# Feed-forward layer of a transformer block in two row halves and two unit blocks, with seven products for eight in its first product too

### Which function is being tuned?

```python
x = x + attn0(xn) + ffn0(xn)         # layer 0, unchanged here
xn = layernorm(x)                    # [2048, 1024] on each core
x = x + attn1(xn) + ffn1(xn)

def ffn1(x):
    Wq1 = clip(round(W1 / (mean(abs(W1)) + 1e-5)), -1, 1)    # [4096, 1024]
    Wq2 = clip(round(W2 / (mean(abs(W2)) + 1e-5)), -1, 1)    # [1024, 4096]
    h = relu(einsum('bsd,fd->bsf', x, Wq1) + b1)
    return einsum('bsf,df->bsd', h, Wq2) + b2
```

### What was edited?

The rows are taken in two halves of 1024 and the hidden units in two blocks of 2048. The order is (half 0, block 0), (0, 1), (1, 1), (1, 0), and each of these has a first and a second product. The first product uses the seven-product form in three of the four and the plain one in (0, 1). Sums of rows (`x_sum`), of weights (`Sums`, 64 of 128x1024) and of hidden values (`h_sum`, 64 of 128x1024) are made on VectorE. Some products add on to a PSUM bank that an engine has read in between: ScalarE copies it, or VectorE adds it in, and the next product goes on in the same bank. The weights of block 0 with their sums are stored to DRAM (`w1_d`, `w2_d`, 3.7 MB each) and loaded back for the last part. The weights of block 1 are loaded in the part (0, 0)'s second product (W1) and in (0, 1)'s first (W2), through four staging slots. Each result row is still read from `res_d` once and stored once.

```diff
+    w1_d = nc.dram_tensor("w1_d", [128, 28672], FP8, kind="Internal").ap()
+    w2_d = nc.dram_tensor("w2_d", [128, 28672], FP8, kind="Internal").ap()
...
+    stage = st_slot + [MC[:, :], b2r[:, :], slot4[4], slot4[5], Rf[2][:, 3072:4096]]
+    ch_g = [chan(f"g{k}") for k in range(9)]
+    stage_free = [None] * 9
+    order = [0, 1, 2, 3] * 4 + [0, 1, 2, 3, 6, 7] * 2 + [0, 1, 2, 3] + [4, 5, 3, 8] * 8
...
+    w1_rule = {"S1": ("A21", "+", "A22"), "S2": ("S1", "-", "A11"), "S4": ("A12", "-", "S2"),
+               "S3": ("A11", "-", "A21")}
+    w2_rule = {"T1": ("B12", "-", "B11"), "T2": ("B22", "-", "T1"), "T4": ("B21", "-", "T2"),
+               "T3": ("B22", "-", "B12")}
...
-    def ffn1(j, fc):
-        fb, f0 = fc // 8, (fc % 8) * 128
-        b = take()
-        prs = [(w1q(fb, dc, f0, 128), xn(dc, TS * j, TS)) for dc in range(8)]
-        prs[0] = prs[0] + (w1_tok[fb],)
-        tok = group(b, prs)
...
+    def ffn1(p, b, w1t, between):
+        def mm(bk, name, n, rhs, start, stop, *after):
+            return product(bk, [(w1_piece(name, k)[:, 128 * n:128 * n + 128], rhs[:, k, :], w1t(name, k))
+                                for k in range(4)], start, stop, *after)
+        def keep(n, i, bk, tok):
+            return act.do(lambda s: s.copy(tmp[n % 2][i], pb[bk][:, :]), tok, tmp_free[n % 2][i])
+        def plus(n, i, bk, tok, kept):
+            o = tmp[n % 2][i]
+            return dve.do(lambda v: v.tensor_tensor(o, pb[bk][:, :], o, ALU.add), tok, kept)
+        def xs(n):
+            return Xs[:, n - 1]
+        old = None
+        for n in range(9):
+            if n < 8:
+                X, Y, Z = take(), take(), take()
+                t_p1 = mm(X, "A11", n, x_blk(p, 0, 0), True, False)
+                k1 = keep(n, 0, X, t_p1)
+            if n:
+                oX, oY, o12, o2, oy = old
+                tmp_free[(n - 1) % 2][1] = relu(b, n - 1, 1, tmp[(n - 1) % 2][1], o12)
+                t_p7 = mm(oX, "S3", n - 1, xs(3), False, False, o2, xs_tok[p, 3])
+                o22 = plus(n - 1, 2, oX, t_p7, oy)
+                tmp_free[(n - 1) % 2][2] = relu(b, n + 7, 1, tmp[(n - 1) % 2][2], o22)
+            between(2 * n)
+            if n < 8:
+                t_p5 = mm(Y, "S1", n, xs(1), True, False, xs_tok[p, 1])
+                ky = keep(n, 2, Y, t_p5)
+                t_p2 = mm(Z, "A12", n, x_blk(p, 1, 0), True, True)
+                o11 = plus(n, 0, Z, t_p2, k1)
+                freed[Z] = o11
+                tmp_free[n % 2][0] = relu(b, n, 0, tmp[n % 2][0], o11)
+            if n:
+                t_p4 = mm(oX, "A22", n - 1, xs(4), False, True, o22, xs_tok[p, 4])
+                freed[oX] = relu(b, n + 7, 0, pb[oX][:, :], t_p4)
+            between(2 * n + 1)
+            if n < 8:
+                t_p6 = mm(X, "S2", n, xs(2), False, False, k1, xs_tok[p, 2])
+                k2 = keep(n, 1, X, t_p6)
+                t_p3 = mm(Y, "S4", n, x_blk(p, 1, 1), False, True, ky)
+                o12 = plus(n, 1, Y, t_p3, k2)
+                freed[Y] = o12
+                old = (X, Y, o12, k2, ky)
+        return t_p4
...
+        what = {"X1": (None, "B11"), "Z2": (None, "B21"), "Y5": ("S1", "T1"), "X6": ("S2", "T2"),
+                "X7": ("S3", "T3"), "Y3": ("S4", "B22"), "X4": (None, "T4")}
+        goes = {"X1": (0, 0), "Z2": (0, 0), "Y5": (1, 1), "X6": (0, 1), "X7": (1, 1), "Y3": (0, 1), "X4": (1, 0)}
+        nxt = {"Y5": "S1", "X6": "S2", "X7": "S3", "Y3": "S4"}
+        bank = {}
+        read = {}
+        cnt = {}
+        seq = [(0, k) for k in ("X1", "Z2", "Y5", "X6", "Y3", "X7")] + [(1, "X1"), (0, "X4")]
+        seq += [(1, k) for k in ("Y5", "X6", "Z2", "X7", "Y3", "X4")]
+        seq += [(u, k) for u in (2, 3) for k in ("X1", "Y5", "X6", "Z2", "X7", "Y3", "X4")]
+        for name in ("S1", "S2", "S3", "S4"):
+            h_sum(0, name)
...
-        gather(product("3", "12+22"), ("12", add), ("22", add))
-        gather(product("4", "21+11"), ("21", add), ("11", add))
-        gather(product("5", "22"), ("11", add), ("12", sub))
...
+            row, hf = goes[k]
+            c = 8 * p + 2 * u + row
+            y = yrow[c][:, 512 * hf:512 * hf + 512]
+            t = dve.do(lambda v, y=y, bk=bk: v.tensor_tensor(y, pb[bk][:, :], y, ALU.add),
+                       tok, y_done.get((c, hf), r_tok[c]))
+            y_done[c, hf] = read[u, k[0]] = t
+            if k in ("Z2", "Y3", "X4"):
+                freed[bk] = t
+            cnt[c, hf] = cnt.get((c, hf), 0) + 1
+            if last and cnt[c, hf] == (1 if (row, hf) == (1, 0) else 2):
+                store(c, hf, t)
+            if k in nxt and u < 3:
+                h_sum(u + 1, nxt[k])
+            between(s_n)
...
+    w1s[0].make(16)
+    def side(n):
+        w2s[0].make(1)
+    for c in range(8):
+        res_load(c)
+    e1 = ffn1(0, 0, w1s[0].at, side)
+    w2s[0].make(16)
+    t_last = w1s[0].tok["S3", 3]
+    stash_store(0, t_last)
+    stash_store(1, t_last)
+    stash_store(2, w2s[0].tok["T3", 3])
+    stash_store(3, w2s[0].tok["T3", 3])
+    w1v.load(4)
+    def side(n):
+        if n >= 4 and n % 2 == 0:
+            w1v.step(1 + (n % 4 == 0), e1, ss_tok[0], lag=1)
+    e2 = ffn2(0, 0, w2s[0].at, False, side)
+    w1v.step(16, e1, ss_tok[0], lag=1)
+    w1v.end(0, e1, ss_tok[0])
+    w2v.load(4)
+    def side(f):
+        w1s[1].make(2 if f < 4 else 1, e1, ss_tok[1])
+        if f < 8:
+            w2v.step(2, e2, ss_tok[2], lag=1)
+        if f == 8:
+            w2v.end(0, e2, ss_tok[2])
+        if f < 4:
+            x_sum(1, f + 1, e1)
+        w2s[1].make(2, e2, ss_tok[2], ss_tok[3])
+    w1s[1].todo, s3 = w1s[1].todo[:12], w1s[1].todo[12:]
+    e3 = ffn1_plain(0, 1, w1s[1].at, side)
+    w2s[1].make(16, e2, ss_tok[2], ss_tok[3])
+    w1s[1].todo += s3
+    def side(n):
+        if n >= 4:
+            w1s[1].make(1, e3)
+        if n in (7, 13, 20):
+            c = 8 + 2 * (7, 13, 20).index(n)
+            res_load(c)
+            res_load(c + 1)
+    e4 = ffn2(0, 1, w2s[1].at, True, side)
+    for c in range(8, NCH):
+        if r_tok[c] is None:
+            res_load(c)
+    e5 = ffn1(1, 1, w1s[1].at, nothing)
+    stash_load(0, e5)
+    stash_load(1, e5)
+    e6 = ffn2(1, 1, w2s[1].at, False, nothing)
+    stash_load(2, e6)
+    stash_load(3, e6)
+    e7 = ffn1(1, 0, lambda name, k: sl_tok[1 if name in ("S1", "S2", "S4") else 0], nothing)
+    e8 = ffn2(1, 0, lambda name, k: sl_tok[3 if name in ("T1", "T2", "T4") else 2], True, nothing)
+    sp.prog.append((tuple(t for o in out_tok[8:] for t in o), lambda e: None, None, 0))
```

More of the change, by code:

```diff
@@ L740, in pv1, with unit_place @@
         y_tok[c] = ch_ys[c % 6].dma(pool, bass.AP(res_d.tensor, c * 128 * D, [[D, 128], [1, D]]), buf, t)
[L743 to L753, removed]
+    stage = st_slot + [MC[:, :], b2r[:, :], slot4[4], slot4[5], Rf[2][:, 3072:4096]]
+    ch_g = [chan(f"g{k}") for k in range(9)]
+    stage_free = [None] * 9
+    order = [0, 1, 2, 3] * 4 + [0, 1, 2, 3, 6, 7] * 2 + [0, 1, 2, 3] + [4, 5, 3, 8] * 8
+    q_user = [None] * 9
     q_done = {}
     q_tok = {}
[L757 to L763, removed]
+    def unit_place(u):
+        n, blk = u % 16, u // 32
+        k, i = divmod(n, 4)
+        if u // 16 % 2 == 0:
+            h, dc = i // 2, k + 4 * (i % 2)
+            src = bass.AP(W1T.tensor, 128 * dc * DFF + 2048 * blk + 1024 * h, [[DFF, 128], [1, 1024]])
+            return src, R8[5][:, 8192 * h + 1024 * dc:8192 * h + 1024 * dc + 1024]
+        f = 2 * k + i % 2 + 8 * (i // 2)
+        return rows(W2T, 16 * blk + f), R8[0][:, 1024 * f:1024 * f + 1024]
     def unit_load(u):
@@ L769, in unit_load @@
             return False
[L770 to L775, removed]
+        q_tok[u] = ch_g[s].dma(sp, stage[s], unit_place(u)[0], *stage_free[s])
         q_user[s] = u
@@ L780, in unit_done, with __init__ @@
         q_done[u] = t
[L781 to L784, removed]
         stage_free[order[u]] = (t,)
     class Units:
-        def __init__(self, lo, hi, dst):
-            self.ld, self.nx, self.hi = lo, lo, hi
-            self.dst = dst
+        def __init__(self, lo):
+            self.ld, self.nx, self.hi = lo, lo, lo + 16
             self.open = []
@@ L802, in begin @@
             src = stage[order[u]]
-            t = act.do(lambda s: s.activation(src, src, AF.Relu, bias=c_q, scale=rq[:, u // 32:u // 32 + 1]),
+            t = act.do(lambda s: s.activation(src, src, AF.Relu, bias=c_q, scale=rq[:, u // 16 % 2:u // 16 % 2 + 1]),
                        q_tok[u], t_thr[0])
@@ L809, in end @@
                 u, t = self.open.pop(0)
-                dst, src = self.dst(u), stage[order[u]]
+                dst, src = unit_place(u)[1], stage[order[u]]
                 unit_done(u, dve.do(lambda v, dst=dst, src=src: v.tensor_scalar(
@@ L822, in step @@
                 self.load(6)
[L824 to L871, removed]
+    w1u, w2u, w1v, w2v = Units(0), Units(16), Units(32), Units(48)
+    w1k = R8[5].rearrange("p (q k c) -> p q k c", q=4, k=4)
```

(244 more changed lines are left out.)

### Where does the old version spend its time?

How to read it: one execution, slowest core, us unless ns; L and a number is a source line. 1 busy time by engine, 2 the same in 40 slices (tenths; PEclk the granted TensorE clock), 3 DMA queues, 4 the chain that set the end, 5 groups by cost and what they waited for, 6 DMA issues and landing times.

```text
span 995.2 us, 12929 instructions; the slowest of 8 cores (992.4 to 995.2 us)
## 1 busy us (share of the span) xinstructions
PE 972.0 (98%) x4656; PEld 446.1 (45%) x4656; DVE 429.5 (43%) x629; ACT 387.3 (39%) x609; POOL 113.3 (11%) x99
## 2 busy tenths in 40 slices
PE   4899999999999999999999999999999999999998
PEld 1344444434454445444444444444444444444443
DVE  0478105655144505544566599951035202620073
ACT  0556433414765584245338578102420133003300
POOL 3110000015300601350150000000000000000000
PEclk9999999999999999999999999999999999999999
DMA  9999914038888978254858795322002200110011
GB/s 130 190 214 223 163 56 149 15 90 257 220 249 253 260 231 289 68 119 146 247 152 252 241 309 188 114 96 74 1 1 85 85 1 1 64 64 1 1 43 42
DMA packets 58543, 133.90 MB, mean 135 GB/s; under 512 B 21458, under 2 KB 21842, under 8 KB 58482
## 3 DMA queue, kind: packets, MB, share of 16 engines
q1 hardware_dynamic: 46930, 103.56, 35.5%
q0 software_dynamic: 11264, 29.43, 13.3%
q10 hardware_dynamic: 288, 0.10, 0.0%
HBM read 124.75 MB, written 16.78 MB: 142 GB/s over the span
## 4 chain that ended last, share of the span: by engine, by line
PE 86%; DMA 8%; DVE 3%; issue 1%; POOL 1%; ACT 0%; SPq 0%; DVEq 0%; ACTq 0%; POOLq 0%
PE pb L232 74%; PE pb L683 11%; DMA XR<-x 2%; DMA R<-WoT 2%; DMA R<-kern 2%; DMA P<-Wd 1%; POOL R L82 1%; DVE xnat L299 1%; DVE R L535 0%; DVE col L288 0%; PE pb L542 0%; DVE R L536 0%; PE pb L310 0%; SPq L82 0%; DMA XN<-xnat 0%
## 5 line engine op out<-in xcount | busy, mean ns | idle before, releaser
L232 PE MATMUL pb<-XN,R 128*128 128x512 bf16 x1280 | 277.6, 379 | 0.0
L232 PEld LDWEIGHTS pb<-XN,R 128*128 128x128 fp8e4 (+1 forms) x1280 | 125.3, 98 | 151.0
L979 ACT ACTIVATE V<-pb,smallS 128x512 bf16<-128x512 f32 x128 | 87.4, 687 | 254.2 <-PE pb L232 254.2
L232 PE MATMUL pb<-R,XN 128*128 128x512 bf16 (+3 forms) x576 | 118.9, 361 | 0.6 <-ACT R L348 0.5
L232 PE MATMUL pb<-R,P 128*128 128x512 fp8e4 x512 | 111.8, 379 | 0.0
L1012 DVE TENSOR_TENSOR P<-V 128x2048 bf16<-128x2048 bf16 x32 | 38.0, 1217 | 167.9 <-ACT V L979 167.9
L1041 DVE TENSOR_TENSOR R<-pb,R 128x512 f32<-128x512 f32 x80 | 52.6, 686 | 81.3 <-PE pb L232 81.2
L232 PEld LDWEIGHTS pb<-R,XN 128*128 128x128 bf16 x576 | 53.8, 98 | 58.2 <-issue 4.3
L803 ACT ACTIVATE R<-R,col 128x1024 f32<-128x1024 f32 x52 | 63.8, 1243 | 38.6 <-DMA R<-W1T 21.9
L232 PEld LDWEIGHTS pb<-R,P 128*128 128x128 bf16 x512 | 50.1, 98 | 60.4
L589 ACT ACTIVATE R<-R 128x1024 f32<-128x1024 f32 x64 | 67.4, 1054 | 19.5 <-DMA R<-W1T 12.7
(11 more groups left out here) (105 smaller groups left out, 813.0 us busy)
## 6 DMA issues: line engine op xcount, KB each, us to landing
R<-W1T SPq DMA_DIRECT2D x64, 512.0 KB, 6.9
R<-W2T SPq DMA_DIRECT2D x52, 512.0 KB, 6.9
XR<-x SPq DMA_DIRECT2D x16, 512.0 KB, 8.8
R<-x POOLq DMA_DIRECT2D x16, 512.0 KB, 11.4
res_d<-R POOLq DMA_DIRECT2D x16, 512.0 KB, 9.7
R<-res_d SPq DMA_DIRECT2D x16, 512.0 KB, 5.2
out<-R SPq DMA_DIRECT2D x32, 256.0 KB, 2.0
R<-kern SPq DMA_DIRECT2D x4, 1024.0 KB, 11.8
```

Source lines behind the costliest of these rows:

```text
L232: t.matmul(o, lhs, rhs, start=f, stop=l))
L979: t = act.do(lambda s: s.activation(hid(fc), pb[b][:, :], AF.Relu, scale=QUN ** -2, bias=b1h[:, fc:fc + 1]), tok, t_b1h)
```

### How long did it take before?

| | |
|---|---|
| median of 3 runs | 997.39 us (996.65 to 997.88) |
| the profiled execution's own time | 996.71 us |
| its span, slowest core (all: 992.4 to 995.2) | 995.2 us |
| TensorE busy | 972.0 us, 98% |
| VectorE, ScalarE, GpSimd busy | 429.5, 387.3, 113.3 us |
| granted TensorE clock | 1.0 in nearly all of the span |
| chain that ended last | PE 86%, DMA 8%, DVE 3% |
| TensorE's waits for others | 15.3 us for WoT at the start, 4.6 us for all else |

### Did it help?

New time over old: 0.997, so close to no change.

The changed kernel takes 994.94 us (median of 11 runs), the kernel before 997.39 us in the runs beside them; the ratio is 0.997 with a 95% interval of 0.9957 to 0.9984, so 1.6 to 4.3 us less. The profiled execution took 991.98 us; its slowest core has a span of 990.4 us, against 995.2 us before. Three of the 11 runs of the changed kernel (1019 to 1172 us, with some cores at a lower clock) and two of those before (1127 and 1172 us) were much slower, and the ratio leaves them out. In the other eight the slowest core's span was 989.6 to 994.1 us, and the median core's 988.4 to 990.9 us.

The account below looks back on a forecast made before the run. TensorE, busy throughout at the full granted clock, was taken to set the time. 997.4 - 20.7 (fewer multiplications) + 4 (phase ends) + 4 (second block's weights) + 1 (rest) = 985.7, rounded down to 985 us; range 977 to 996.

Parts of the forecast that it names:

- 96 multiplications fewer, 20.7 us: First product of the feed-forward stage: 928 multiplications instead of 1024 on TensorE, at 215 ns each, saving 20.7 us.
- Seven passes on ScalarE and three on VectorE fit in six microseconds: New first product, per 28 multiplications: ScalarE needs about 4.8 us, VectorE 4.4 us with sums, so both fit.
- reading a bank between two products is hidden: New first product: reads of a bank fall while other banks are being filled, except at the end of a phase.
- The end of a first product costs 1.3 us: Last bank's last two products chain through one copy, addition and activation: 1.3 us, in three phases 4 us.
- 1 us for the rest: Allowance of 1 us for everything the other terms did not cover.
- 4 us for the second block's weights: Second product: loads over four slots behind 3.7 MB stores, 2.5 us a unit where 2.3 are planned; 4 us.
- the 8.7 us of the dense stretch: Time a 512 KB load took to land when transfers were dense, used to price four slots at 2.5 us a unit.
- Strongest way to slower: Late units block gathering, TensorE waits every second product of two phases: 25 us of stalls, about 1003 us; slower 0.07.

### Why was the prediction wrong?

The forecast was 985 us, 977 to 996; the kernel took 994.94 us. The direction was right and the time just inside the range, but the gain is 2.4 us and not 12. The main cause is the first load of W1's second block, which is issued behind 3.7 MB of stores: with the first four loads issued ahead of those stores, and nothing else touched, the kernel took 986.78 us against 995.07 us of the kernel before on the same chip, 5.8 us (within some 2 us) better than the change as it was made.

- *96 multiplications fewer, 20.7 us.* Right: 4560 for 4656, and 233 in 50 us where the new first product runs dense.
- *Seven passes on ScalarE and three on VectorE fit in six microseconds, and reading a bank between two products is hidden.* Right inside a part: from 885 to 935 us TensorE never idles.
- *The end of a first product costs 1.3 us, three times, 4 us.* Right: 0.9 + 0.3 us three times, 3.6 us.
- *1 us for the rest.* Mis-sized. At the entrance of the stage TensorE waits 2.3 us, because ScalarE's copy stands behind a relu, and that behind additions for which VectorE is late; on four of the eight cores the clock then falls for a while (a mean of 0.93 from 575 to 600 us, 98 or 99 multiplications in 22.66 us of busy time, 1.5 us). I had put a price on the exit of the pipelined form and none on its entrance. With the sums of rows made earlier the wait fell to 1.2 us, so VectorE's backlog is part of it. Each of 11 pauses in the stage also costs about 0.16 us beside its wait, because TensorE's last multiplication goes through the array with none behind it (379 ns and not 215): 1.8 us, which no term had.
- *4 us for the second block's weights, units of 512 KB that come in over four staging slots, by a pace of 2.5 us a unit where 2.3 are planned.* This step failed. The stores were named in the same sentence but left out of the arithmetic. On the slowest profiled core it came to 9.2 us: 4.5 us until the first unit was there, 2.3 us of lowered clock, and 2.4 us of waits behind it, 0.9 us for the last unit of W1, which is limited behind the last gathering (VectorE's additions out of the banks), and 1.5 us in the next part, where relus that free banks stand behind passes over units of W2. The loads took 4.0 and 5.3 us to land in the median, not the 8.7 us of the dense stretch, so in the product where W1 comes in the pace was met once the first unit was there; the latency of the first load, 16.6 us, was not 8.7 but that of everything queued ahead of it. With the 3.7 MB stored twice that wait grew from 4.5 to 14.3 us and the kernel took 1005.54 us.
- *Strongest way to slower, every late unit blocking the gathering.* The first unit did so, once, and the later ones did not.

The sum with the measured terms, for the slowest profiled core: -20.7 + 3.6 + 2.3 + 4.5 + 2.3 + 2.4 + 1.8 = -3.8 us. From the stage's first multiplication to the end of the span this core takes 414.3 us, where every core took 417.8 to 417.9 before: 3.6 us less. The span of the slowest core fell by 4.8 us, from 995.2 to 990.4, but 1.2 us of that lie before the stage, which began at 576.1 and not 577.3 us. The time of the kernel fell by 2.4 us. The wait for the first unit is uneven (1.0 to 4.5 us by core) and so is the clock after it: in the profiled execution the stage takes 410.2 to 414.5 us by core, and it begins at 572.8 to 579.8 us, where it began at 574.5 to 577.3 before. In the timed runs the slowest core stood 1.1 to 4.1 us above the median core. Where the unevenness of the core that ends last comes from was not traced run by run.

The 1.5 us in the part where W2 comes in are the only place where the four slots may set the pace: ScalarE's passes in front of those relus had themselves waited 1.3 and 0.3 us for units of W2 to land. With the 0.9 us before them they stayed in every run (2.3 to 2.8 us together on the slowest cores), and what they come from was read from the trace but not tested. And the kernel with all changes but the plain first product in every part took 999.58 us, 4.5 us more than before: the halves, blocks, stores and loads have a price of their own. Its stage takes 420.4 to 421.0 us, 2.9 us more than before, and those same waits with their three pauses are 3.0 us; where the rest of the 4.5 us lies was not traced. The seven-product form, with the loads first, pays 12.8 us back.

### What carries over to other kernels?

Price a load by what stands ahead of it in its queue: by the bytes, and by the moment until which the issue in front of it has to wait. Put the transfers that something waits for first; here the bulk stores went behind them and no other wait of TensorE grew. Where an engine both prepares data and frees banks in program order, one late transfer stops TensorE through it, so look at the first item of a new phase, not only at the pace of the phase. A pipelined form has an entrance and an exit, and both need a price.

### What did the runs show of the hardware?

In the changed kernel TensorE's clock fell to half after short idle times in a run that was otherwise dense. After 4.5 us idle, to 645.2 us, the granted clock was 0.50 until about 650 us. After a wait of 2.5 us on core 6 it was 0.56 and 0.58 in the next two stretches of 2 us (the first of them here), while core 0, after a wait of 2.5 us in the same place, kept 1.00:

```profile
642.00:644.00 2.00, 1.92 (x5) 0.72 (x6) 1.73 (x3) 2.00 (x2) 0.00 (x0) 0.56 0.45 57
```

```profile
642.00:644.00 2.00, 0.37 (x2) 0.22 (x3) 1.81 (x3) 0.02 (x1) 0.00 (x0) 1.00 0.76 174
644.00:646.00 2.00, 2.00 (x11) 0.88 (x9) 0.68 (x2) 1.24 (x1) 0.00 (x0) 1.00 0.96 358
```

So the same wait costs one core more than another: at the entrance 2.3 us on some cores and 2.3 + 1.5 us on others. A kernel that is timed by its slowest core tends to pay the larger price. At the entrance, a wait of 2.3 us was followed by a lowered clock on four cores of eight (on six with the loads first), and one of 1.2 us on none.
